# Two PSUM banks used in alternation, and the values' bias added where the turned outputs are split

### What does this kernel compute?

```python
x = y
n = layernorm(x)
q, k, v = (n @ W.T + b for W, b in ((Wq, bq), (Wk, bk), (Wv, bv)))
att = softmax(q @ k.T / sqrt(64))              # for each head
x = x + (att @ v) @ Wo.T + bo
n = layernorm(x)
shared = sum(gelu(n @ up_s[e].T) @ down_s[e].T for e in range(2))
gate = top4(softmax(n @ router.T))             # 16 experts
routed = sum(gate[:, e] * gelu(n @ up_r[e].T) @ down_r[e].T for e in range(16))
out = x + shared + routed
```

### What does the change do?

The two banks of `ps_m` are given out anew. In pair x the keys of x+2 take bank x % 2 and the queries the other one, the values take bank x % 2, the turn again the other, and the output projection bank 0 (bank 1 for pair 14 alone); the first four pairs, where values come early, differ in places. TensorE's waits are rewritten to guard the reads of the new banks. The values' bias is added in the split of the turned outputs, on ScalarE and VectorE, and `weigh_bias`, `output_bias` and their tiles go.

```diff
         def proj_bank(x, which):
-            return (ps_s, ps_o, ps_m)[x][:, which, :] if x < 3 else ps_m[:, 0, :]
+            return (ps_s, ps_o)[x][:, which, :] if x < 2 else ps_m[:, 1 if x == 3 else (x + which) % 2, :]
         def wo_bank(x):
-            return ps_m[:, x == X - 1, :]
+            return ps_m[:, x == X - 2, :]
+
+        def turn_bank(x):
+            return ps_m[:, x % 2 if x > 0 else 1, :]
         def v_bank(g, kc):
             if g == 0:
                 return (ps_m if kc < 2 else ps_z)[:, kc % 2, :]
-            return ps_m[:, 1, :]
+            return ps_m[:, kc % 2 if (g, kc) != (1, 1) else 0, :]
...
-                act.activation(oT_hi[:, x % 2, :], ps_m[:, 0, :], ACT.Copy).then_inc(S["oTh_ok"], 1)
+                act.activation(oT_hi[:, x % 2, :], turn_bank(x), ACT.Identity, bias=v_bias(x)).then_inc(S["oTh_ok"], 1)
...
-                nc.vector.tensor_tensor(oT_lo[:, x % 2, :], ps_m[:, 0, :], oT_hi[:, x % 2, :], ALU.subtract).then_inc(S["oTl_ok"], 1)
+                nc.vector.scalar_tensor_tensor(out=oT_lo[:, x % 2, :], in0=turn_bank(x), scalar=v_bias(x), in1=oT_hi[:, x % 2, :],
+                                               op0=ALU.add, op1=ALU.subtract).then_inc(S["oTl_ok"], 1)
...
-            def weigh_bias():
-                pe.wait_ge(S["bv_ok"], 2)
-                for j in range(PAIRS):
-                    c, d = AT[("o", j)], ps_m[:, 1, 0:1]
-                    wait_weights(c)
-                    ins = three(d, w_hi[:, c, :], w_lo[:, c, :], bv_hi[:, j:j + 1], bv_lo[:, j:j + 1],
-                                start=j == 0, stop=j == PAIRS - 1)
-                ins.then_inc(S["b_turned"], 1)
...
                     if at == place["proj_k"] and x + 2 < X:
-                        if x > 1:
-                            pe.wait_ge(*((S["acc_ok"], sums(x - 2)) if adds_up(x - 2) else (S["oTl_ok"], x - 1)))
...
+                        pe.wait_ge(*((S["vlo_ok"], 1) if x == 0 else (S["qlo_ok"], 3) if x == 1
+                                      else (S["vlo_ok"], 6) if x == 2 else (S["oTl_ok"], x - 1)))
...
                     if at == place["proj_q"] and x + 2 < X:
-                        pe.wait_ge(*((S["vlo_ok"], 2) if x == 0 else (S["kstep_ok"], x + 3)))
...
+                        elif x % 2 == 1:
+                            pe.wait_ge(S["acc_ok"], sums(x - 2))
+                        elif x < 13:
+                            pe.wait_ge(S["vlo_ok"], NB + x)
...
                     if at == place["proj_v"] and g + 1 < VG:
-                        pe.wait_ge(S["vlo_ok"], NB + x)
...
+                        pe.wait_ge(*((S["vlo_ok"], 5) if x == 1 else (S["kstep_ok"], x + 3)))
...
                     if at == place["wo"] and x > 0 and adds_up(x - 1):
+                        if x < LAST:
+                            pe.wait_ge(*((S["vlo_ok"], NB + x + 1) if g + 1 < VG else (S["kstep_ok"], min(x + 3, X))))
+                        else:
+                            pe.wait_ge(S["gTl_ok"], 1)
                         out_proj(x - 1)
```

### What did one profiled run look like?

The page is one execution under the profiler, slowest core; times in us unless marked ns, Lnnn a source line. Parts: engine busy times, 40 slices in busy tenths (PEclk is TensorE's granted clock), DMA queues, the critical chain, the costliest instruction groups (busy, mean ns, idle before and its releaser), DMA issues.

```text
span 228.6 us, 6434 instructions; the slowest of 8 cores (227.9 to 228.6 us)
## 1 busy us (share of the span) xinstructions
PE 217.2 (95%) x2660; PEld 121.6 (53%) x2660; DVE 183.2 (80%) x302; ACT 138.5 (61%) x249; POOL 174.8 (76%) x175
## 2 busy tenths in 40 slices
PE   7899899999999999999999899999998999999993
PEld 2323556555665665555656555566565557444430
DVE  3488899997998798888979998888898726597464
ACT  2597776659674777575747555866464457539430
POOL 1099799998887898889899987777778863475551
PEclk9999999999999999999999999999999999999999
DMA  6992000000000000000000000000000000000011
GB/s 131 257 296 80 0 3 6 0 4 0 3 3 0 3 3 0 3 4 0 3 0 3 3 1 3 3 0 3 1 3 3 0 3 3 0 0 4 1 46 46
DMA packets 4109, 5.28 MB, mean 23 GB/s; under 512 B 624, under 2 KB 2288, under 8 KB 4080
## 3 DMA queue, kind: packets, MB, share of 16 engines
q1 hardware_dynamic: 3808, 4.74, 7.3%
q10 hardware_dynamic: 272, 0.13, 0.2%
HBM read 4.35 MB, written 0.52 MB: 21 GB/s over the span
## 4 chain that ended last, share of the span: by engine, by line
PE 67%; DVE 21%; issue 6%; ACT 4%; POOL 1%; POOLq 0%; DVEq 0%; ACTq 0%
PE ps_s L869 15%; DVE mx L586 6%; PE ps_o L861 5%; PE ps_o L862 5%; PE ps_o L863 5%; PE ps_z L835 4%; PE ps_m L795 4%; PE ps_m L799 3%; PE ps_m L796 3%; PE ps_o L951 3%; PE ps_s L877 3%; DVE o_sb L597 3%; PE ps_m L903 3%; ACT p L435 2%; DVE q_lo L574 2%
## 5 line engine op out<-in xcount | busy, mean ns | idle before, releaser
L316 POOL TENSOR_TENSOR p_lo<-p 128x512 bf16<-128x512 f32 x126 | 133.1, 1081 | 23.3 <-ACT p L435 23.2
L435 ACT ACTIVATE p<-ps_s 128x512 f32<-128x512 f32 x128 | 69.7, 596 | 55.0 <-PE ps_s L869 29.5
L586 DVE TENSOR_REDUCE mx<-ps_z 128x2 bf16<-128x1024 f32 x60 | 73.3, 1221 | 7.4 <-PE ps_z L835 7.0
L861 PE MATMUL ps_o<-vt,p 128*128 128x65 bf16 x512 | 56.2, 193 | 0.6 <-DVE o_sb L597 0.4
L861 PEld LDWEIGHTS ps_o<-vt,p 128*128 128x128 bf16 x512 | 47.6, 97 | 16.2 <-issue 4.8
L862 PE MATMUL ps_o<-vt,p 128*128 128x64 bf16 x512 | 56.2, 195 | 0.0
L863 PE MATMUL ps_o<-vt,p_lo 128*128 128x65 bf16 x512 | 55.8, 192 | 0.0
L862 PEld LDWEIGHTS ps_o<-vt,p 128*128 128x128 bf16 x512 | 47.7, 97 | 5.7
L863 PEld LDWEIGHTS ps_o<-vt,p_lo 128*128 128x128 bf16 x512 | 47.8, 99 | 0.0
L869 PE MATMUL ps_s<-q_hi,kt 64*128 64x512 bf16 x128 | 25.0, 387 | 2.4 <-ACT p L435 1.8
L869 PE MATMUL ps_s<-q_hi,k_lo 64*128 64x512 bf16 x128 | 24.3, 376 | 0.0
(11 more groups left out here) (171 smaller groups left out, 377.8 us busy)
## 6 DMA issues: line engine op xcount, KB each, us to landing
w<-w SPq DMA_DIRECT2D x12, 256.0 KB, 7.9
x1T<-yT SPq DMA_DIRECT2D x1, 512.0 KB, 8.3
outT<-o_st SPq DMA_DIRECT2D x4, 128.0 KB, 1.8
y_tok<-y SPq DMA_DIRECT2D x1, 256.0 KB, 9.4
y_tok<-y ACTq DMA_DIRECT2D x1, 128.0 KB, 2.8
y_tok<-y SPq DMA_DIRECT2D x1, 128.0 KB, 3.4
w<-w SPq DMA_DIRECT2D x1, 128.0 KB, 7.0
b_col<-b_cols SPq DMA_DIRECT2D x1, 12.5 KB, 5.7
```

What stands on the lines that cost most here:

```text
L316: nc.gpsimd.tensor_tensor(p_lo[:, h, kc, :], p32[:, h, kc, :], p_hi(h, kc), ALU.subtract).then_inc(S["plo_ok"], 1)
L435: act.activation(p32[:, h, kc, :], ps_s[:, s % 2, :], ACT.Exp, scale=SCALE).then_inc(S["exp_ok"], 1)
L586: nc.vector.tensor_reduce(mx[:, x % 2, :, t], max_banks(x, t)[:, :, :], AX.X, ALU.max).then_inc(S["max_ok"], 1)
L861: mm(d, ph, vh, start=(kc == 0 and t == 0), stop=False, skip_group_check=True)
```

### How fast was the old version?

| | before |
|---|---|
| time, median of 3 | 230.35 us |
| profiled execution, its time | 230.43 us |
| its span, slowest core | 228.6 us |
| TensorE matmul busy | 217.2 us, 95% |
| VectorE busy | 183.2 us, 80% |
| GpSimd busy | 174.8 us, 76% |
| ScalarE busy | 138.5 us, 61% |
| granted TensorE clock | 0.997 to 1.0 on every core |

### What happened to the run time?

New time over old: 0.9934, so faster.

The changed kernel takes 228.75 us (median of 4 runs, 228.52 to 228.80) against 230.23 us beside it: a ratio of 0.9934 with a 95% interval of 0.9921 to 0.9948, or 1.5 us less. The slowest core's span went from 228.6 to 227.0 us.

What follows compares the result with a forecast made beforehand. TensorE, busy 95% of the span, was taken to bound the kernel where the change acts. The sum was 230.35 - 0.67 (bias matmuls) - 0.6 (bank waits) + 0.2 (given back), rounded to 229.4 us, range 228.5 to 230.3 us.

Steps and rivals of the forecast that it cites:

- bank waits: TensorE's waits for `ps_m` banks VectorE still reads: 0.7 us once, 0.6 us in three; half of 1.3 us goes, about 0.6.
- what is given back: Behind the last pair, the split with a bias is longer on ScalarE and VectorE: up to 0.18 us lost, summed as 0.2.
- bias matmuls: The 24 TensorE matmuls that turned the values' bias, from 71.77 us to the scores at 72.44 us: 0.67 us goes, certain.
- The small operations: ScalarE and VectorE operations that go with the bias matmuls: under waits that nobody felt, so no gain counted.
- a few tenths more: In the last pairs, TensorE waits for exponentials behind ScalarE's longer split: a few tenths of a us may go.
- The way to the other side: Exponentials 0.09 us later in all 15 pairs, new bank waits binding: 1.8 against 0.67 us, 231.5 us; slower by over 0.2%: 0.10.

Runs made afterwards that it cites:

- the bias half alone: Kernel before, with the values' bias added in the split of the turned outputs and `weigh_bias` gone, banks and waits untouched: 229.64 us, ratio 0.9973.
- the banks' half alone: Changed kernel with the old way of the bias put back (24 matmuls, small addition on VectorE, splits without a bias): 229.24 us, ratio 0.9954.

### Why was the prediction right, and where its steps missed?

**The direction and the range held.** The forecast was 229.4 us, within 228.5 to 230.3 us, and the kernel takes 228.75 us. The forecast gain of 0.95 us was too small by 0.5 us. The prediction's terms don't add up to its figure: 230.35 - 0.67 - 0.6 + 0.2 is 229.28 us, a gain of 1.07 us. Of its terms two were too small (bank waits, what is given back), one was too large (bias matmuls), and one gain of 0.3 us was put at nothing; the errors partly cancel. The direction didn't hang on that unforeseen gain: with it taken away (one small split put back) the kernel took 229.02 us, still faster than before and within the range.

**The main cause.** The largest part of the gain is one stall in one pair. In pair 10 VectorE takes the statistics of the second layer norm's input ahead of the key step (its read of the projected keys), and the queries' projection, which took the same bank as the keys, stood 0.75 us for it. With the banks alternating it starts 0.18 us ahead of the key step, and the turn behind it loses a further wait of 0.17 us. Together TensorE gains 0.99 us there. With that one wait put back the kernel takes 229.66 us, 0.91 us more than the changed one; with the banks changed and the bias left as it was it takes 229.24 us against 230.31 us.

**Waits for a bank: right in kind, the term mis-sized.** The prediction added up 1.3 us of such waits and took half, 0.6 us, for fear of the waits of the new order. In TensorE's starts 0.99 us went in pair 10 alone. The single wait of 0.7 us went whole, because the queries now take a bank whose last reader had ended 2 us earlier, and none of the new waits shows in TensorE's list. A wait of 0.7 us at one instruction is to be judged by itself: will the new wait at that instruction be over by then? It was.

**The bias matmuls: right, a little too large.** The prediction took 0.67 us, from the first of them to the scores behind. But some gap stands before those scores without the matmuls too: from the last product ahead of them to the scores it was 0.70 us and is 0.12 us. So what went is 0.58 us: TensorE's lead over the kernel before is 0.49 us at 64 us, ahead of them, and 1.07 us behind them.

**The small operations: wrong.** The prediction said that the small ScalarE and VectorE operations of the bias lay under waits that nobody felt. One of them, VectorE's split of 8 columns in 0.16 us, let GpSimd start its split of weights ahead of VectorE's next operation, the split of the router's weights. That then took 1.16 us instead of 0.16, VectorE came late to the row maxima, and TensorE lost 0.3 us. With that small split (and the ScalarE copy that it reads) put back into the changed kernel, the router split took 1.14 us and TensorE lost 0.4 us there, on all eight cores; the kernel took 229.02 us, which by itself isn't clear of 228.75 us.

**What is given back: right in place, too small.** The prediction took 0.2 us for the longer split behind the last pair; a few tenths more that might go in the last pairs it named but left out of its sum. The longer ScalarE half costs 0.09 us (687 ns against 598) and VectorE's 0.06 us (748 against 684), so 0.15 us at a place where both are on the path. But they are on it twice: TensorE's lead falls by 0.17 us where the output projection of pair 14 waits for its split, at 191 us, by 0.15 us for pair 15 at 198 us, and by 0.06 us in small steps before: in all 0.38 us. With the bias half alone the same losses stand in the trace (0.36 us), and with the banks' half alone, which keeps the short splits, none does. The Trainium skill, in "ScalarE: Activation LUTs", section "What ACT_TABLE_LOAD costs", says that a scale or bias given by a pointer to one value per partition adds about 93 ns to an activation; the 89 ns here agree.

**The way to the other side.** The prediction's strongest case for a slower kernel, 231.5 us, was that the longer split delays an exponential in all 15 pairs and that new waits bind. In the middle of the attention neither lengthened a wait of TensorE: from 72 us to the jump in pair 10 the two traces keep the same distance.

The sum as it turned out, in TensorE's starts: 0.99 (pair 10) + 0.58 (bias matmuls) + 0.3 (router split) + 0.2 (smaller jumps before pair 5, whose cause stays open) - 0.38 (longer splits) = 1.69 us, where the trace of the slowest cores shows 1.68, all eight cores behind their start 1.6, and the times 1.5 us.

### What carries over to other kernels?

When buffers are given out in another way, look for the one place where the engine that reads them is late, and not for a small saving in each round: here the uses changed banks in every pair, and of the 1.1 us that this brought one wait was worth 0.9 us. When small operations are removed from an engine that isn't the bottleneck, ask which operation they pushed behind another engine's, since that can cost more than they take. Subtracting the starts of the same instructions in two traces shows such places at once, where TensorE's busy time shows 0.5 us of the 1.5. Leaving out the start, which differed by up to 1.5 us between cores of one execution, makes effects of 0.2 us visible that the medians hide.

### What did the runs show of the hardware that was not expected?

In these traces a VectorE operation whose two inputs are both in SBUF waits for a running GpSimd operation to end. The split of 128x16 took 0.16 us when it started 0.02 us ahead of GpSimd's 128x512 split (in the changed kernel and in that with the bias half alone). It took 1.16, 1.14 and 1.14 us when it started 0.04 to 0.05 us behind it (in the kernel before, with the banks alone, and with the small split put back), and ended within 0.04 us of GpSimd's end each time. The split of the values beside it, which reads one of its inputs from PSUM, took its usual 0.68 us while the same GpSimd operation ran. The keys' low halves (128x512, both inputs in SBUF) meet the same in 14 pairs of each kernel: started while a GpSimd operation ran, they took 0.82 to 1.46 us, and each ended 0.55 us behind that operation's end. GpSimd waits in its turn: its split of 128x512 that comes up during such a low half takes 1.48 to 1.49 us instead of 1.03 to 1.04. The Trainium skill, in "SBUF — State Buffer", section "SBUF: two separate sides", gives the rule: of a VectorE operation with two SBUF inputs and a GpSimd operation that reads SBUF, the one that starts first has the ports that they share for the whole instruction, and "the other fully blocks". The traces agree, with the times above. It takes little to decide which engine is first: 0.07 us of order on VectorE turned into 1 us there, and into 0.3 to 0.4 us of TensorE's time.

The 24 matmuls of one column, each with weights of its own, were cheap: they started some 0.025 us apart (all 24 within 0.58 us), though each shows as 0.16 us long.
